# The bias of K as a product with one row on TensorE, in a two-layer kernel

## The edit

VectorE's step that adds the bias goes away with its places and its semaphore. TensorE adds the bias row to the K half of the bank between the two products, as a product with one row: a weight of ones (1 x 128) times bkv (1 x 256). ScalarE waits for TensorE, takes both relus of K and the copy of V from the bank, and signals the bank as read after the copy. All places of the other steps stay.

```diff
--- before.py
+++ after.py
@@ -80,7 +80,6 @@
 V_DOWN = (34, 37, 67, 69)
 V_STATS0 = (-32, 2)
 V_STATS1 = (45, 73)
-V_K = (53, 55, 57, 60, 79, 82, 84, 86)
 V_BLOCKS = 90
 V_DIV = (93, 94, 96, 98, 99, 100, 102, 102)
 V_OUT = (101, 104, 109, 112)
@@ -183,6 +182,7 @@
         eps = sb("eps", [P, NT])
         spare = sb("spare", [P, 2])
         zero = sb("zero", [1, 1])
+        one = sb("one", [1, 1])
         scale_sb = sb("scale_sb", [P, 5, 6])
         sdown = sb("sdown", [P, 2])
 
@@ -279,7 +279,7 @@
         xnt_ps1 = sem("xnt_ps1"); xh_done1 = sem("xh_done1"); xl_done1 = sem("xl_done1")
         q_ps = sem("q_ps"); qm_done = sem("qm_done"); qe_done = sem("qe_done"); qf_done = sem("qf_done")
         q_read = sem("q_read")
-        kv_ps = sem("kv_ps"); kv_sb = sem("kv_sb"); v_done = sem("v_done"); km_done = sem("km_done"); ke_done = sem("ke_done")
+        kv_ps = sem("kv_ps"); kv_read = sem("kv_read"); km_done = sem("km_done"); ke_done = sem("ke_done")
         kf_done = sem("kf_done"); kv_acc = sem("kv_acc")
         kv_kept = sem("kv_kept")
         ksum_done = sem("ksum_done"); kvx_done = sem("kvx_done")
@@ -547,17 +547,17 @@
                 nc.scalar.activation(xh1[:, c, :], bank[:, :], ACT.Copy, scale=X_SCALE).then_inc(xh_done1, 1)
 
             def k_parts(m, t):
-
-                act.wait_ge(kv_sb, 8 * m + t + 1)
+                bank = x_bank("kv", m, t)
+                act.wait_ge(kv_ps, 8 * m + t + 1)
+                if m or t >= 2:
+                    act.wait_ge(kf_done, 8 * m + t - 1)
+                nc.scalar.activation(k_all[:, 1, t % 2, :], bank[:, 0:H], ACT.Relu, scale=-1.0).then_inc(km_done, 1)
+                nc.scalar.activation(k_all[:, 0, t % 2, :], bank[:, 0:H], ACT.Relu)
                 if m or t >= 2:
                     act.wait_ge(kv_acc, 8 * m + t - 1)
-                nc.scalar.activation(vx[:, t % 2, :, 0:P],
-                                     x_bank("kv", m, t)[:, H:2 * H].rearrange("p (c m) -> p c m", c=KC),
-                                     ACT.Copy).then_inc(v_done, 1)
-                nc.scalar.activation(k_all[:, 1, t % 2, :], k_all[:, 0, t % 2, :], ACT.Relu, scale=-1.0)\
-                    .then_inc(km_done, 1)
+                nc.scalar.activation(vx[:, t % 2, :, 0:P], bank[:, H:2 * H].rearrange("p (c m) -> p c m", c=KC),
+                                     ACT.Copy).then_inc(kv_read, 1)
                 act.wait_ge(km_done, 8 * m + t + 1)
-                nc.scalar.activation(k_all[:, 0, t % 2, :], k_all[:, 0, t % 2, :], ACT.Relu)
                 nc.scalar.activation(k_all[:, 1, t % 2, :], k_all[:, 1, t % 2, :], ACT.Exp, scale=-1.0)\
                     .then_inc(ke_done, 1)
 
@@ -662,6 +662,7 @@
             nc.gpsimd.memset(neg_half[:, :], -0.5)
             nc.gpsimd.memset(eps[:, :], LN_EPS)
             nc.gpsimd.memset(zero[:, :], 0.0)
+            nc.gpsimd.memset(one[:, :], 1.0)
             nc.gpsimd.memset(vx[:, :, :, P:P + 1], 1.0)
             nc.gpsimd.memset(ones, 1.0).then_inc(const_set, 1)
             pool.wait_ge(const_set, 1)
@@ -919,13 +920,6 @@
                 dve.wait_ge(x2_tok, 4 * m + 2 * j + 2)
                 moments(1, x2tok[j], range(j * BT, (j + 1) * BT), stats1, 2 * m + j + 1, agg1)
 
-            def k_bias(m, t):
-                dve.wait_ge(kv_ps, 8 * m + t + 1)
-                if m or t >= 2:
-                    dve.wait_ge(kf_done, 8 * m + t - 1)
-                nc.vector.tensor_tensor(out=k_all[:, 0, t % 2, :], in0=x_bank("kv", m, t)[:, 0:H], in1=bkv_sb[:, 0:H],
-                                        op=ALU.add).then_inc(kv_sb, 1)
-
             def head_blocks(m):
 
                 dve.wait_ge(kv_acc, 8 * m + 8)
@@ -998,9 +992,6 @@
                         add_y(b, k)
                     for b in due(n, V_DOWN[k]):
                         add_down(b, k // 2, k % 2)
-                for t in range(NT):
-                    for m in due(n, V_K[t]):
-                        k_bias(m, t)
                 for m in due(n, V_BLOCKS):
                     head_blocks(m)
                 for t in range(NT):
@@ -1032,7 +1023,7 @@
                     elif what == "chan":
                         pe.wait_ge(xh_done1, 4 * m + k + 1)
                     elif what == "kv":
-                        pe.wait_ge(v_done, 8 * m + k + 1)
+                        pe.wait_ge(kv_read, 8 * m + k + 1)
                     elif what == "q":
                         pe.wait_ge(q_read, 4 * m + k + 1)
                     elif what == "att":
@@ -1181,14 +1172,14 @@
                 bank = x_bank("kv", m, t)
                 pe.wait_ge(xh_done1, 4 * m + 2 * (t // BT) + 2)
                 x_free("kv", m, t)
-                for k in range(KC):
-                    last = mm(bank[:, :], xs1[:, k, t * P:(t + 1) * P], wkv_sb[:, k, :],
-                              start=(k == 0), stop=(k == KC - 1))
-                last.then_inc(kv_ps, 1)
+                mm(bank[:, :], xs1[:, 0, t * P:(t + 1) * P], wkv_sb[:, 0, :], start=True, stop=False)
+
+                mm(bank[:, 0:H], one[:, :].to_broadcast([1, P]), bkv_sb[0:1, 0:H], start=False, stop=False)
+                mm(bank[:, :], xs1[:, 1, t * P:(t + 1) * P], wkv_sb[:, 1, :], start=False, stop=True).then_inc(kv_ps, 1)
 
             def kv_sum(m, t):
                 pe.wait_ge(kf_done, 8 * m + t + 1)
-                pe.wait_ge(v_done, 8 * m + t + 1)
+                pe.wait_ge(kv_read, 8 * m + t + 1)
                 both = pz[:, 0:KC * (P + 1)]
                 if t == 0:
```

## What the kernel has to compute

```python
Q = elu(x @ wq.T + bq) + 1
K = elu(x @ wk.T + bk) + 1
V = x @ wv.T + bv
KV = einsum('bhsd,bhse->bhde', K, V)
out = einsum('bhsd,bhde->bhse', Q, KV) / (einsum('bhsd,bhd->bhs', Q, K.sum(-2))[..., None] + 1e-8)
return out @ wo.T + bo
```

## The kernel as it stood

| | |
|---|---|
| time, median of 3 runs (lowest to highest) | 830.41 us (829.99 to 834.04) |
| the profiled execution's own time | 835.54 us |
| its span in the trace | 833.7 us |
| mean granted TensorE clock | 0.925 |
| TensorE matmul busy | 650.3 us (78%) |
| VectorE busy | 686.8 us (82%) |
| ScalarE busy | 538.7 us (65%) |
| GpSimd busy | 598.5 us (72%) |
| chain that ended last | PE 28%, DVE 22%, POOL 18%, issue 17%, ACT 11% |

### One profiled run, no edit

One profiled execution on the slowest core, in us unless ns is written; L12 is line 12 of the kernel. 1 busy time (PEld: TensorE's weight loads), 2 busy tenths in 40 slices (PEclk: granted clock), 3 DMA queues, 4 the chain that ended last, 5 costly groups with the idle time before them and its releaser, 6 DMA issues.

```text
span 833.7 us, 10652 instructions
## 1 busy us (share of the span) xinstructions
PE 650.3 (78%) x2836; PEld 263.2 (32%) x2836; DVE 686.8 (82%) x1104; ACT 538.7 (65%) x1050; POOL 598.5 (72%) x561
## 2 busy tenths in 40 slices
PE   0406756868988879988988779979888798889798
PEld 0102111322433334423333334324333243234353
DVE  1588997988999997999999987999999978994252
ACT  2726673677879854588789844777799724565541
POOL 1278786778989894689989873888899855764341
PEclk9756867879999999999999999999999999999899
DMA  9460525052505260334323430626041601400001
GB/s 310 127 176 1 130 76 152 8 123 76 152 1 129 77 151 14 67 126 116 88 61 95 124 79 13 157 74 152 13 105 64 152 13 38 115 1 1 1 1 51
DMA packets 42781, 71.09 MB, mean 85 GB/s; under 512 B 5729, under 2 KB 12385, under 8 KB 42721
## 3 DMA queue, kind: packets, MB, share of 16 engines
q1 hardware_dynamic: 38832, 63.07, 29.6%
q10 hardware_dynamic: 3888, 7.34, 2.4%
HBM read 32.12 MB, written 4.72 MB: 44 GB/s over the span
## 4 chain that ended last, share of the span: by engine, by line
PE 28%; DVE 22%; POOL 18%; issue 17%; ACT 11%; DMA 2%; SPq 1%; DVEq 0%; POOLq 0%; ACTq 0%
DVE xr L862 11%; POOL b_ring L721 9%; PE pa L1082 8%; PE pz L1157 4%; DVE prod L876 3%; PE px L1248 2%; ACT xr L453 2%; POOL hid L726 2%; PE y L1148 2%; DVE th L882 2%; PE px L1244 2%; PE px L1185 2%; POOL hid_raw L732 1%; POOL dt_sb L705 1%; DVE stats L798 1%
## 5 line engine op out<-in xcount | busy, mean ns | idle before, releaser
L721 POOL TENSOR_TENSOR b_ring<-dtb,bc 128x512 f32<-128x512 f32 x256 | 323.9, 1278 | 52.7 <-DVE xr L862 34.1
L453 ACT ACTIVATE xr<-dtb,a_neg 128x512 f32<-128x512 f32 x256 | 176.5, 690 | 63.8 <-DVE prod L876 53.6
L876 DVE TENSOR_TENSOR prod<-xr,bc 128x512 f32<-128x512 f32 x256 | 172.1, 672 | 0.0
L862 DVE TENSOR_TENSOR_SCAN xr<-xr,carry,b_ring 128x512 f32<-128x512 f32 x128 | 163.8, 1280 | 2.4 <-ACT xr L453 1.1
L862 DVE TENSOR_TENSOR_SCAN xr<-xr,b_ring 128x512 f32<-128x512 f32 x128 | 155.9, 1219 | 6.7 <-ACT xr L453 5.7
L1082 PE MATMUL pa<-wide,q_w 128*128 128x512 f16 (+1 forms) x384 | 95.7, 380 | 21.4 <-DVE th L882 11.9
L1148 PE MATMUL y<-prod,reduce_w 128*32 128x512 f32 x512 | 78.1, 686 | 19.0 <-DVE prod L876 19.0
L726 POOL TENSOR_TENSOR hid<-th,hid 128x512 f16<-128x512 f32 x64 | 74.2, 1160 | 13.9 <-ACT hid L468 13.9
L732 POOL TENSOR_TENSOR hid_raw<-th,hid_raw 128x512 f16<-128x512 f32 (+1 forms) x48 | 55.6, 1158 | 39.5 <-ACT hid_raw L478 39.5
L1082 PE MATMUL pa<-xh,q_up 128*128 128x512 f16 x128 | 51.8, 405 | 28.9 <-POOL wkv_sb L763 17.3
L460 ACT ACTIVATE th<-pa,scale_sb 128x512 f32<-128x512 f32 x64 | 43.2, 674 | 45.5 <-PE pa L1082 45.3
(11 more groups left out here) (153 smaller groups left out, 1121.2 us busy)
## 6 DMA issues: line engine op xcount, KB each, us to landing
bc<-bc_scratch SPq DMA_DIRECT2D x64, 256.0 KB, 3.1
dtb<-dt_sb SPq DMA_DIRECT2D x64, 256.0 KB, 4.3
dtb<-dtu SPq DMA_DIRECT2D x64, 256.0 KB, 4.9
xtok<-in_x_tok SPq DMA_DIRECT2D x8, 512.0 KB, 5.9
xc<-in_x_cm SPq DMA_DIRECT2D x8, 512.0 KB, 6.5
out_cm<-xc ACTq DMA_DIRECT2D x16, 256.0 KB, 2.0
wide<-in_w SPq DMA_DIRECT2D x2, 704.0 KB, 9.7
hid_raw<-in_w_up ACTq DMA_DIRECT2D x1, 1024.0 KB, 6.4
```

The lines of the kernel that those rows point to most:

```text
L453: nc.scalar.activation(xr[:, n % RING, :], dtb[:, 0, slot, :], ACT.Exp, scale=a_neg[:, k:k + 1]).then_inc(a_done, 1)
L721: nc.gpsimd.tensor_tensor(out=b_ring[:, n % BRING, :], in0=dtb[:, 1, slot, :], in1=bc[:, 0, nb, :], op=ALU.mult).then_inc(b_done, 1)
L862: nc.vector.tensor_tensor_scan(out=bank, data0=bank, data1=b_ring[:, n % BRING, :], initial=carry[:, v:v + 1] if j else 0.0, op0=ALU.mult, ...
L876: nc.vector.tensor_tensor(out=prod[:, n % PROD, :], in0=xr[:, n % RING, :], in1=bc[:, 1, nb, :], op=ALU.mult).then_inc(prod_done, 1)
```

## On the chip

The edit cost 1.9% of the run time.

The changed kernel takes 848.45 us in the median of 4 runs (845.63 to 851.27), against 832.22 us before on the same chip: a ratio of 1.0193, with a 95% interval of 1.0140 to 1.0247. It is slower by 16 us, where 9 us less was predicted.

The account below looks back on a forecast made before the run. VectorE was taken to bound the kernel: 12 us of adds and perhaps 10 of waits leave, GpSimd caps the gain near 12 to 15, later bank release and ScalarE's waits take a few back: 9 us less, 821 us (811 to 831).

Parts of the forecast that it names:

- The size of the product: On TensorE, one added 256-column product per tile, priced between 0.15 and 0.48 us: roughly 0.3 us, 10 us over the kernel.
- TensorE's slack: In the two 80 us stretches with a second-layer attention stage, TensorE has 11 to 15 us of slack for the product.
- VectorE sets the pace, and 12 us of adds and 10 of waits leave it: In 80 us attention stretches VectorE, busy 75.8 us, is limiting; 12 us of adds, perhaps 10 of waits leave.
- the next limit: GpSimd, busy 72.7 us in 80, limits after about 3 us, capping the gain over four batches near 12 to 15.
- The bank held longer: ScalarE frees the bank after three passes, 0.8 us later, 0.4 given back; with ScalarE's new waits a few us lost.
- the strongest way to a slower kernel: ScalarE's waits delay scan decays and the held bank stops TensorE: 13 us against 8 gained, 835 us; slower chance 0.10.

## Afterwards

### Why the prediction was wrong

The change was expected to bring 9 us and cost 16. The main cause of the outcome is the one-row product on TensorE, which I had priced at 0.3 us for a tile and took to be hidden: the sum had no term for it. From the first product of a tile to the next work it holds TensorE 0.81 us more, and most of that reached the end: with the product taken out of the changed kernel the ratio to before is 0.9948 (0.9929 to 0.9966); with it, and also with it alone added to the kernel before, it is 1.0193.

**The size of the product (the step that failed first).** The prediction set its price at 0.3 us, between 0.15 us for 129 columns and 0.48 us for 512, taken from groups of the trace before by dividing their time by their count. Both were read wrongly: the counts are of records, and a float32 product has two, so the bracket was 0.30 to 0.96 us. For its columns alone the new product lies inside: one of 128 rows with the same 256 columns, in place of the one row, holds TensorE 0.42 us for a tile and costs 8 us in all (ratio 1.0047, less the 0.9948 without any). The other half, 0.39 us for a tile and 12 us in the kernel, comes with the one row. In the trace the one-row weights and those of the product behind them are loaded only at the start of their own product, while with 128 rows they are loaded under the one before (0.42 us ahead of the bias product's start). The load itself isn't slower: 183 ns for one row, 190 ns for 128. Taking the row's weights from 128 different words in place of one repeated word changed nothing that can be measured (1.0174, 1.0117 to 1.0231). The kernel before shows late loads too, wherever the shape of the weights changes from 128x128 to 128x32 or back. One such place (the last line is the weight load, the others are matmuls):

```profile
351.89 1.06 PE L1148 MATMUL y<-prod,reduce_w 128*32 128x512 f32 x8
352.88 0.39 PE L1082 MATMUL pa<-xh,q_gate 128*128 128x512 f16 x1
...
352.88 0.10 PEld L1082 LDWEIGHTS pa<-xh,q_gate 128*128 128x128 f16 x1 [0.84 <-issue]
```

Between 260 and 740 us of that trace there are 74 such changes without a wait in them, and in all of them the load starts within 0.01 us of its product. So late loads come with a change of shape and not with one row alone, and a product of one row between two of 128 makes two such changes for each tile. (Not every change does it: in four steps there from 128x96 weights back to 128x128 the load was 0.43 us ahead.) That the loads come late is shown; that TensorE empties itself at each such change is the reading that I put on it, and so is that the 0.39 us come from it. The Trainium skill, "TensorEngine Tiling (Array Packing)", section Tiling Modes, says that changing the tiling mode drains TensorE. The late loads and the 0.39 us fit that, if one row counts as a mode of its own; no row shows the drain itself. The Trainium skill, "TensorE: Matmul & The Clock Gate", section LDWEIGHTS (loading the stationary operand), says that a load of fewer rows takes as long as one of 128; the 183 against 190 ns agree.

**TensorE's slack.** The prediction spread the product over "an engine with 11 to 15 us of slack in 80". That slack is an average, and the feed-forward products (`pa`), for which ScalarE and VectorE wait, stand behind the new product in the same queue. 32 times 0.81 us is 26 us, and 20 of them (2.45%) were paid. This step would have failed with the size right, too: the product of 128 rows, 0.42 us for a tile or 13 us in all, cost 8 us and left the kernel at 1.0047 of before (1.0023 to 1.0071). The path is in the waits of VectorE between 180 and 760 us (total us, times, longest us), before:

```profile
DVE k_all L926 <- PE px L1185: 10.5, 9, 1.7
...
DVE th L889 <- PE pa L1082: 6.6, 7, 2.1
...
DVE xr L862 <- ACT xr L453: 5.7, 9, 1.2
DVE th L882 <- ACT th L460: 1.5, 2, 0.8
```

after:

```profile
DVE xr L863 <- ACT xr L453: 14.7, 12, 2.0
DVE th L883 <- ACT th L460: 13.3, 5, 3.8
DVE th L890 <- PE pa L1073: 10.6, 10, 2.4
```

VectorE's 10.5 us of waiting for the K and V product are gone, but its wait for ScalarE's tanh went from 1.5 to 13.3 us and that for TensorE's gate product (before L889, after L890) from 6.6 to 10.6. ScalarE's tanh is late because TensorE's `pa` is. The closer comparison is with the changed kernel without the product, where the same two waits are

```profile
DVE th L890 <- PE pa L1073: 5.9, 4, 2.1
DVE th L883 <- ACT th L460: 4.3, 4, 2.4
```

With the product they are 13.7 us more. VectorE's last scan starts at 761.3 us with it and at 747.3 without, 14.0 us later. (The wait for the scan's decays, 14.7 against 16.4 us, moved the other way by 1.7.)

About half of the loss against the kernel before fell behind the scan. VectorE's last scan starts at 753.5 us there and at 761.3 after, so 7.8 of the 15.8 us between the two traces were lost by then, and 8.0 behind it. There TensorE is granted half clock (1.2 GHz) for a while, after ten us in which it was busy for 4.17 (before) and 3.69 (after). Before and after, the stretch from the first K and V product of that part until about where the clock was back (us, then busy us and instructions of PE, PEld, DVE, ACT, POOL, then PEclk, DMA share, GB/s):

```profile
780.00:785.00 5.00, 4.71 (x6) 2.03 (x7) 0.42 (x1) 1.16 (x4) 3.81 (x4) 0.54 0.00 0
```

```profile
789.00:801.00 12.00, 11.83 (x17) 4.08 (x18) 0.00 (x0) 3.08 (x10) 4.80 (x6) 0.50 0.00 0
```

At the half clock the product costs more: the K and V product of the second tile starts 5.03 us after the first one's in place of 3.57. The clock stayed down for about 12 us here, but for 6 in the run with the row's weights from different words, so I don't read the whole difference of the two traces in this part as the product's. From the last scan to the end that run took 86.0 us, the changed kernel 88.2, the one without the product 82.1, and the kernel before 80.2.

**VectorE sets the pace, and 12 us of adds and 10 of waits leave it.** The adds did leave, but the waits came back as others. Of the 16.1 us of waits for the K and V product that the prediction read, only 10.5 stood between 180 and 760 us, and of the adds 28, not 29, lay in the scan. Without the product the gain was 0.5%, about 4 us, and a variant that also released the bank at once took 0.9985 of before (0.9962 to 1.0008). VectorE's wait for the decays in the changed kernel without the product, between 180 and 760 us:

```profile
DVE xr L863 <- ACT xr L453: 16.4, 12, 2.2
```

The wait for ScalarE's decays is 16.4 us; it was 5.7 before. The 10.7 us more are as much as the 10.5 that had gone. GpSimd, which the prediction took for the next limit, was not: in the same stretch VectorE's scans waited 0.2 us for its inputs. VectorE had stood still for the K and V product at places where the decay for its next scan wasn't ready either. One such place, before (VectorE ends L876, waits for the product, adds the bias, and starts the scan):

```profile
195.35 0.67 DVE L876 TENSOR_TENSOR prod<-xr,bc 128x512 f32<-128x512 f32 x1
195.57 1.28 ACT L453 ACT_TABLE_LOAD   x1
...
196.86 0.69 ACT L453 ACTIVATE xr<-dtb,a_neg 128x512 f32<-128x512 f32 x1
197.09 0.42 DVE L926 TENSOR_TENSOR k_all<-px,bkv_sb 128x256 f32<-128x256 f32 x1 [1.06 <-PE px L1185]
...
197.59 1.29 DVE L862 TENSOR_TENSOR_SCAN xr<-xr,carry,b_ring 128x512 f32<-128x512 f32 x1
```

and without VectorE's add and the product:

```profile
192.70 1.28 ACT L529 ACT_TABLE_LOAD   x1
...
193.99 1.15 ACT L529 ACTIVATE dt_sb<-dt_sb 128x512 f32<-128x512 f32 x2
...
194.82 0.67 DVE L877 TENSOR_TENSOR prod<-xr,bc 128x512 f32<-128x512 f32 x1
...
195.16 1.28 ACT L453 ACT_TABLE_LOAD   x1
...
196.46 0.69 ACT L453 ACTIVATE xr<-dtb,a_neg 128x512 f32<-128x512 f32 x1
...
197.18 1.29 DVE L863 TENSOR_TENSOR_SCAN xr<-xr,carry,b_ring 128x512 f32<-128x512 f32 x1 [1.69 <-ACT xr L453]
```

Before, VectorE waits 1.06 us and adds for 0.42, and the scan starts at 197.59. ScalarE's decay, begun at 196.86 and 0.69 long, ended at 197.55, so the scan could not have started sooner. With the add gone VectorE is free at 195.49 and waits 1.69 us for that same decay. ScalarE is late there because two loads of its tables, 1.28 us each, lie around the logarithm (L529). A wait that the profile puts down to one releaser can lie in the shadow of another, and then its removal is worth nothing. That the tables are what limits the whole gain was not tried alone; it is read from this place, and stays open for the others.

**The bank held longer** was put down as a cost of a few us, and as part of the strongest way to a slower kernel (ScalarE and the bank, 835 us). It cost nothing that was seen where it could be tested: with the bank given back right after V's copy, as before, the kernel without the product was no faster. The time did end on that other side, beyond it, and by a mechanism that the prediction had not named.

### What to carry to other kernels

Count how many records one product has before dividing a group's time by its count, and price a small product by one of the same shape, rows included: one that uses one row amid products of 128 rows cost twice what its columns did, and the identity times a row that all partitions hold does the same sum for less (though here it was still no gain over VectorE's add, at 1.0047 of before). Work moved to an engine with slack can cost most of its time (20 of 26 us here) where that engine has something queued behind it that others wait for; ask what stands behind it, not how busy the engine is. Before counting a wait as gained, look at when the next instruction's other input was ready.

### What was not expected of the hardware

The step from 128 rows of weights to one and back: 0.39 us for a tile at full clock (2.61 us against 2.22 with 128 rows), though the one-row weights load in 183 ns against 190. And, in the kernel before as well, weights of 128x32 after some of 128x128, or the other way, are loaded only when their own product starts (within 0.01 us of it in 74 places).
